# Perceiver kernel on eight cores: residual rows laid by ScalarE, context output by slices, and smaller reorderings

### What is the reference?

```
x = x + cross_attention(n(x), ctx)     # 8 heads of 64, 2048 keys of 384, + bo
x = x + gated_linear_attention(n(x))   # 16 heads, a scan over the 128 rows
x = x + chosen_token_attention(n(x))   # the 64 rows of the highest gate, 16 heads
x = x + one_head_cross_attention(n(x), ctx)   # q, k, v with biases, width 512
x = x + distance_attention(n(x))       # 16 heads of 32, qkv and output projection
x = x + experts(n(x))                  # 16 experts of width 128, relu, sigmoid gate
...
scan:      state = state * g + k v^T ; out = q state
           o = (o - mean(o)) / sqrt(var(o) + 1e-5) ; y = (silu(x Wg + bg) * o) Wo
distance:  dot = q k^T ; dist = q^2 + k^2 - 2 dot + 1e-6 ; score = dot^2 / dist
           (causal mask, softmax over the keys, weighted sum of v)
```

### What does the change do?

- Residual sums of the first cross attention, the scan and the one-head cross attention: a float32r matmul of any two operands opens each half bank (`open_rows`, start of an accumulation), ScalarE then copies the rows of x over what it left (`lay_rows`), and the products accumulate on that.
- Scan: the queries are masked in four instructions, the first two blocks of rows and then the last two, each in two column groups; the third gate tile is projected while the block products are masked, ahead of the weighing, and the fourth right behind the weighing.
- Chosen tokens: the two copies of the selection are made by one instruction; the sum and inverse of the first half of heads come before the copy of the turned probabilities; one `stay_warm` product is taken out.
- One-head cross attention: the last chunk's addition, the turning, the copy and the product with the values' weights go by slices of 128 columns, each slice turned into a bank of its own.
- Distance attention: the dot products are made once; VectorE copies them and adds them to the distance's other terms; turning, copying and weighing of the probabilities go in two halves, the first copied by ScalarE.

```diff
@@ -578,6 +581,10 @@
                     act.wait_ge(xt_ps, XT_COUNT[i] + c)
                     copy(XT[:, 2 * c:2 * c + 2, :], by_tile(XT_BANKS[i][c], 2)).then_inc(xt_ready, 1)
 
+            def lay_rows(i, c, count):
+                act.wait_ge(opened_ps, count)
+                copy(PS[:, ROW_BANKS[i][c], 0:W], X[:, HALVES[c]]).then_inc(laid_done, 1)
@@ -655,6 +662,8 @@
                     take_rinv(n // 2 - 1)
...
                 take_turned(n, 2)
+            lay_rows(1, 0, 1)
+            lay_rows(1, 1, 2)
             take_rinv(HEAD_PAIRS - 1)
@@ -708,9 +717,12 @@
             gate_exp(0, GU01_PS)
             link(gate_exp(1, GU01_PS))
             gate_sigmoid(0)
+            act.wait_ge(x_done, 2)
+            lay_rows(2, 1, 3)
+            gate_exp(2, GU2_PS)
             square_weighed(0)
             square_weighed(1)
-            gate_exp(2, GU2_PS)
+            lay_rows(2, 0, 4)
             inverse_deviation(0)
             link(gate_exp(3, GU3_PS))
@@ -783,8 +795,12 @@
             act.activation(c_weight[:, :], c_nb[:, :], ACT.Exp, scale=-1.0, bias=c_nb_least[:, 0:1]).then_inc(cweight_done, 1)
             take_chunk_hi(2)
             take_chunk_hi(3)
-            act.wait_ge(cot_ps, 1)
-            copy(c_ot[:, :, :], by_tile(5, KC)).then_inc(cot_done, 1)
+            act.wait_ge(bias_added, 2)
+            lay_rows(4, 0, 5)
+            lay_rows(4, 1, 6)
+            for d in range(KC):
+                act.wait_ge(cot_ps, d + 1)
+                copy(c_ot[:, d, :], PS[:, COT_BANKS[d], 0:P]).then_inc(cot_done, 1)
...
-            act.wait_ge(a_ps, ADOT_PS)
-            act.activation(a_d2[:, :, :], by_tile(7, KD), ACT.Square, scale=-0.5).then_inc(a_act, 1)
-            act.wait_ge(a_ps, ADEN_PS)
-            for pair in PAIRS_OF_TILES:
-                link(act.activation(a_inv[:, pair, :], by_tile(2, KD)[:, pair, :], ACT.Ln))
+            act.wait_ge(a_dve, ADOT_DONE)
+            act.activation(a_d2[:, :, :], a_dot[:, :, :], ACT.Square, scale=-0.5).then_inc(a_act, 1)
+            for i, pair in enumerate(PAIRS_OF_TILES):
+                act.wait_ge(aden_done, i + 1)
+                link(act.activation(a_inv[:, pair, :], a_inv[:, pair, :], ACT.Ln))
                 act.activation(a_inv[:, pair, :], a_inv[:, pair, :], ACT.Exp, scale=-1.0).then_inc(ainv_done, 1)
             for m in range(KD):
...
+            act.wait_ge(a_ps, APT0_PS)
+            copy(a_pt[:, 0:2, :], by_tile(0, 2)).then_inc(a_act, 1)
             act.wait_ge(esel_in, 16)
...
-            dve.tensor_tensor(q_masked[:, :, :], q_dec[:, :].unsqueeze(1).to_broadcast([P, HPF, GF * P]),
-                              head16[:, :].unsqueeze(2).to_broadcast([P, HPF, GF * P]), ALU.mult).then_inc(qmask_done, 1)
             dve.wait_ge(g_act, KSC_DONE)
             for i in range(NBLK):
+                if i % 2 == 0:
+                    for f in range(GF):
+                        cols = slice(f * P + BLK * i, f * P + BLK * (i + 2))
+                        dve.tensor_tensor(q_masked[:, :, cols], q_dec[:, cols].unsqueeze(1).to_broadcast([P, HPF, 2 * BLK]),
+                                          head16[:, :].unsqueeze(2).to_broadcast([P, HPF, 2 * BLK]), ALU.mult
+                                          ).then_inc(qmask_done, 1)
                 n = BLK * (i + 1)
                 dve.wait_ge(ek_done, i + 1)
...
-            for i in range(2):
-                dve.tensor_scalar(f_sel[:, i, :], iota_key[:, 0:CAP], rank_gt[:, 0:1], rank_eq[:, 0:1], ALU.subtract,
-                                  ALU.is_equal).then_inc(sel_done, 1)
-
-            dve.wait_ge(sel_done, 2)
+            dve.tensor_scalar(f_sel[:, :, :], iota_key[:, 0:CAP].unsqueeze(1).to_broadcast([P, 2, CAP]), rank_gt[:, 0:1],
+                              rank_eq[:, 0:1], ALU.subtract, ALU.is_equal).then_inc(sel_done, 1)
+            dve.wait_ge(sel_done, 1)
...
             shifted(0, 7)
             shifted(1, 3)
+            dve.wait_ge(fexp_done, 1)
+            sum_inverse(0)
             dve.wait_ge(ft_ps, 1)
             dve.tensor_copy(f_pt[:, 0:2, :], by_tile(0, 2)).then_inc(fpt_dve, 1)
             dve.wait_ge(fexp_done, 2)
-            sum_inverse(0)
             sum_inverse(1)
             scaled_values(0, 4)
             scaled_values(1, 0)
...
-            add_chunk(3).then_inc(co_done, 1)
+            dve.wait_ge(co_ps, NCH)
+            for d in range(KC):
+                dve.scalar_tensor_tensor(c_o[:, tile_cols(d)], PS[:, 4 + NCH - 1, tile_cols(d)], c_weight[:, NCH - 1:NCH],
+                                         c_o[:, tile_cols(d)], ALU.mult, ALU.add).then_inc(co_done, 1)
...
+            dve.wait_ge(a_ps, ADOT_PS)
+            dve.tensor_copy(a_dot[:, :, :], by_tile(7, KD)).then_inc(a_dve, 1)
+            dve.wait_ge(a_dve, ADOT_DONE)
+            dve.wait_ge(a_ps, ADEN_PS)
+            for pair in PAIRS_OF_TILES:
+                dve.tensor_tensor(a_inv[:, pair, :], by_tile(2, KD)[:, pair, :], a_dot[:, pair, :], ALU.add
+                                  ).then_inc(aden_done, 1)
...
                 dve.tensor_tensor(a_p[:, pair, :], a_p[:, pair, :], a_rinv[:, pair].unsqueeze(2).to_broadcast([P, 2, P]),
                                   ALU.mult).then_inc(ap_done, 1)
-            dve.wait_ge(a_ps, AV_PS)
-            dve.tensor_tensor(a_v[:, :], PS[:, 5, :], a_bv[:, :], ALU.add).then_inc(a_dve, 1)
-            dve.wait_ge(a_ps, APT_PS)
-            dve.tensor_copy(a_pt[:, :, :], by_tile(0, KD)).then_inc(a_dve, 1)
+                if i == 0:
+                    dve.wait_ge(a_ps, AV_PS)
+                    dve.tensor_tensor(a_v[:, :], PS[:, 5, :], a_bv[:, :], ALU.add).then_inc(a_dve, 1)
+            dve.wait_ge(a_ps, APT1_PS)
+            dve.tensor_copy(a_pt[:, 2:4, :], by_tile(2, 2)).then_inc(a_dve, 1)
...
+            def open_rows(i, c, spare=ct_hi):
+
+                mm(PS[:, ROW_BANKS[i][c], 0:W], spare[:, 0, 0:P], spare[:, 0, 0:W], True, False).then_inc(opened_ps, 1)
+
             def output_product(slices):
                 if slices[0] == 0:
                     pe.wait_ge(wo_in, 16)
-                    pe.wait_ge(bias_added, 1)
-                    pe.wait_ge(exp_done, NCH * (XH - 1) + 3)
-                    rows_into(1)
+                    pe.wait_ge(laid_done, 2)
...
+                if n == XH - 1:
+                    open_rows(1, 0)
+                    open_rows(1, 1)
@@ -1501,10 +1538,10 @@
             gate_tile(0)
             gate_tile(1).then_inc(g_ps, 1)
             pe.wait_ge(x_done, 2)
-            pe.wait_ge(qmask_done, 1)
             pe.wait_ge(g_act, KSC_DONE)
             for i in range(NBLK):
                 n = BLK * (i + 1)
+                pe.wait_ge(qmask_done, GF * (i // 2 + 1))
@@ -1514,9 +1551,10 @@
                              q_masked[:, :, c:c + BLK], True, True)
                 ins.then_inc(gs_ps, 1)
             pe.wait_ge(gpt_done, NBLK - 2)
-            pe.wait_ge(x_done, 2)
-            rows_into(2, (1,))
+            open_rows(2, 1)
+            gate_tile(2).then_inc(g_ps, 1)
             pe.wait_ge(gpt_done, NBLK)
+            open_rows(2, 0)
...
-            gate_tile(2).then_inc(g_ps, 1)
+            gate_tile(3).then_inc(g_ps, 1)
             pe.wait_ge(own_ready, 4)
             variance(0)
-            gate_tile(3).then_inc(g_ps, 1)
             variance(1)
 
-            rows_into(2, (0,))
+            pe.wait_ge(laid_done, 4)
             pe.wait_ge(gy_done, 1)
             add_product(2, lambda k: gyt[:, k, :], gwo, (0, 1), KD - 1)
...
-            stay_warm(1, 5)
...
+            pe.wait_ge(cpt_dve, NCH)
+            open_rows(4, 0, cx_hi)
+            open_rows(4, 1, cx_hi)
             weigh_chunk(3)
-            pe.wait_ge(bias_added, 2)
-            rows_into(4)
-            pe.wait_ge(co_done, 1)
-            for d in range(KC):
-                ins = turn(PS[:, 5, tile(d)], c_o[:, tile(d)])
-            ins.then_inc(cot_ps, 1)
-            stay_warm(1, 4)
+            def turn_context_output(d):
+                pe.wait_ge(co_done, d + 1)
+                turn(PS[:, COT_BANKS[d], 0:P], c_o[:, tile(d)]).then_inc(cot_ps, 1)
+
+            def add_context_output(d):
+                pe.wait_ge(cot_done, d + 1)
+                add_product(4, lambda d: c_ot[:, d, :], cw_v, (d,), KC - 1)
+
+            turn_context_output(0)
+            turn_context_output(1)
             pe.wait_ge(cwv_in, 16)
-            pe.wait_ge(cot_done, 1)
-            add_product(4, lambda d: c_ot[:, d, :], cw_v, range(KC), KC - 1)
+            pe.wait_ge(laid_done, 6)
+            add_context_output(0)
+            turn_context_output(2)
+            add_context_output(1)
+            add_context_output(2)
...
             ins.then_inc(a_ps, 1)
-            for m in range(KD):
-                mm(PS[:, 2, tile(m)], query(a_qm, m), a_kt[:, m, :], False, False)
             pe.wait_ge(a_act, AK2_DONE)
             mm(PS[:, 2, :], by_head, flat(a_k2[:, :, :]), False, True).then_inc(a_ps, 1)
...
```

(46 more changed lines are left out.)

### What does the profiler show before the change?

One profiled execution on the slowest core, in us unless ns is written; L12 is line 12 of the kernel. 1 busy time (PEld: TensorE's weight loads), 2 busy tenths in 40 slices (PEclk: granted clock), 3 DMA queues, 4 the chain that ended last, 5 costly groups with the idle time before them and its releaser, 6 DMA issues.

```text
span 258.8 us, 4395 instructions; the slowest of 8 cores (257.5 to 258.8 us)
## 1 busy us (share of the span) xinstructions
PE 247.9 (96%) x1773; PEld 201.2 (78%) x1773; DVE 133.1 (51%) x270; ACT 114.1 (44%) x260; POOL 32.2 (12%) x41
## 2 busy tenths in 40 slices
PE   7999999999999999999999989799999999999996
PEld 7778889888887788888878858766698898695662
DVE  0469264646066686767506693636303461527422
ACT  1168456356352777666624428723422420125210
POOL 1000600000000000000732200095311000100000
PEclk9999999999999999999999999999999999999999
DMA  5994700000000400497799870350039599998000
GB/s 133 290 288 38 238 0 4 1 0 0 3 0 0 162 3 0 110 266 276 205 291 232 318 251 9 73 213 0 3 109 339 169 300 292 259 306 303 3 3 11
DMA packets 24035, 35.58 MB, mean 137 GB/s; under 512 B 4208, under 2 KB 10432, under 8 KB 24016
## 3 DMA queue, kind: packets, MB, share of 16 engines
q1 hardware_dynamic: 23584, 34.52, 43.5%
q10 hardware_dynamic: 432, 0.79, 1.0%
HBM read 35.24 MB, written 0.07 MB: 136 GB/s over the span
## 4 chain that ended last, share of the span: by engine, by line
PE 80%; DVE 10%; ACT 3%; DMA 3%; issue 3%; SPq 0%; DVEq 0%; ACTq 0%
PE PS L1243 66%; PE PS L1268 11%; DMA ctx_in<-in_ctx 3%; PE PS L1827 3%; DVE bn L852 1%; DVE gprob_t L1031 1%; DVE XN L860 1%; DVE negmax L904 0%; ACT rstd L583 0%; DVE f_o L1106 0%; DVE mv L854 0%; DVE k_dec L1018 0%; DVE k_dec L1007 0%; DVE xn_own L860 0%; ACT rstd L584 0%
## 5 line engine op out<-in xcount | busy, mean ns | idle before, releaser
L868 DVE TENSOR_TENSOR kst<-PS,kst 64x512 fp32r<-64x512 f32 x32 | 22.0, 688 | 23.4 <-ACT kst L573 22.8
L573 ACT ACTIVATE kst<-PS 64x512 fp32r<-64x512 f32 x32 | 18.9, 592 | 13.2 <-PE PS L1243 12.7
L620 ACT ACTIVATE probs<-PS,negmax 128x512 f32<-128x512 f32 x32 | 21.6, 686 | 4.7 <-DVE negmax L907 4.7
L1243 PE MATMUL PS<-ident 128*128 128x128 f32 x132 | 20.3, 302 | 1.6 <-POOL ident L506 1.6
L1243 PEld LDWEIGHTS PS<-ident 128*128 128x128 f32 x132 | 18.3, 213 | 3.4 <-issue 1.6
L904 DVE TENSOR_REDUCE negmax<-PS 128x1 f32<-128x1024 f32 x16 | 19.2, 1219 | 2.0 <-PE PS L1243 2.0
L1243 PE MATMUL PS<-wkv_hi,ct_hi 128*128 128x512 f32 x48 | 19.1, 397 | 0.0
L1243 PE MATMUL PS<-wkv_lo,ct_hi 128*128 128x512 f32 x48 | 18.7, 390 | 0.0
L1243 PE MATMUL PS<-wkv_hi,ct_lo 128*128 128x512 f32 x48 | 18.7, 390 | 0.0
L1243 PE MATMUL PS<-ct_hi,wkv_hi 128*128 128x512 f32 x48 | 18.0, 396 | 0.3 <-DVE wkv_lo L868 0.2
L1243 PE MATMUL PS<-ct_lo,wkv_hi 128*128 128x512 f32 x48 | 17.9, 394 | 0.0
(11 more groups left out here) (315 smaller groups left out, 488.1 us busy)
## 6 DMA issues: line engine op xcount, KB each, us to landing
e_val<-in_L_ffn_values SPq DMA_DIRECT2D x4, 1024.0 KB, 12.4
cx<-in_ctx SPq DMA_DIRECT2D x2, 1536.0 KB, 10.6
ctx_in<-in_ctx SPq DMA_DIRECT2D x3, 768.0 KB, 8.5
wq_x<-in_L_xattn_Wq SPq DMA_DIRECT2D x1, 1024.0 KB, 13.3
wo_x<-in_L_xattn_Wo SPq DMA_DIRECT2D x1, 1024.0 KB, 6.6
gwv<-in_L_attn_Wv SPq DMA_DIRECT2D x1, 1024.0 KB, 7.7
gwg<-in_L_attn_Wg SPq DMA_DIRECT2D x1, 1024.0 KB, 13.6
gwo<-in_L_attn_Wo SPq DMA_DIRECT2D x1, 1024.0 KB, 15.6
```

What stands on the lines that cost most here:

```text
L573: return act.activation(out_ap, in_ap, ACT.Copy, scale=scale)
L620: act.activation(probs[:, j, :], PS[:, j, :], ACT.Exp, bias=negmax[:, n:n + 1], accum_out=sums[:, n, j:j + 1]).then_inc(exp_done, 1)
L868: return dve.tensor_tensor(out_ap, full, high.bitcast(F32), ALU.subtract)
L1243: return pe.matmul(bank_ap, lhsT, rhs, start=first, stop=last)
```

### How long did it take before?

| what | value |
|---|---|
| time, median of 3 | 260.62 us (260.49 to 260.76) |
| the profiled execution's own time | 260.49 us |
| its span on the slowest core | 258.8 us (cores 257.5 to 258.8) |
| PE busy | 247.9 us (96%) |
| DVE busy | 133.1 us (51%) |
| ACT busy | 114.1 us (44%) |
| granted TensorE clock | 1.0 on seven cores, 0.999 on one |
| chain that ended last | PE 80%, DVE 10%, ACT 3%, DMA 3%, issue 3% |

### What did the forecast say?

One short chain of hand-overs between TensorE and VectorE or ScalarE was taken to set each layer's end. Savings of 0.6 + 0.25 + 0.5 + 0.7 + 1.1 = 3.15 us gave 257.4 us, between 256.5 and 258.6.

### What happened to the run time?

Change in run time: -0.72%.

| what | before | after |
|---|---|---|
| time, median of 4 | 260.62 us (260.49 to 260.76) | 258.71 us (258.60 to 259.05) |
| ratio | | 0.9928, 95% interval 0.9913 to 0.9942 |
| span of the slowest core | 258.8 us | 256.6 us |

The account below looks back on a forecast made before the run.

Parts of the forecast that it names:

- the first sum: Layer 0's first residual sum: two openers at 0.3 us replace float32 matmuls of about 1.0 us, saving 0.6 us.
- the chosen tokens: Chosen tokens: one selection for two saves 0.25 us; earlier sum and inverse plus one dropped matmul save about 0.5 us.
- the dot products made once: Distance attention: half of 1.95 us of products goes, VectorE's copy and additions lie in its place, net 0.3 us.
- the scan nets to zero: Scan: four maskings add 0.3 us to VectorE's chain, the third gate tile in a wait returns about as much; net 0.
- the one-head output: One-head attention's output: turned slice by slice, its products, which began at 217.10, begin about 0.7 us earlier.
- the distance attention's weighing by halves: Distance attention: weighing by halves starts ahead of the 0.69 us copy of all tiles, saving 0.8 us more.
- The way to the other side: Late ScalarE copies and VectorE steps make TensorE wait in three sums and for masked queries: 261.3 us; slower, chance 0.03.

### Why was the prediction right in direction and too high in size?

The change is 1.9 us faster (258.71 against 260.62), where 3.2 were forecast (257.4 us) with a range that ended at 258.6. The main cause of the gain: work was taken off the chain at four places where TensorE or the hand-over to it sets the end. The largest is the first residual sum, with 0.70 us: with its rows laid by TensorE again and all else as changed, the stretch from the third to the last `ot_x` went from 7.41 back to 8.11 us, and no later stretch moved by more than 0.02 (the ratio to the kernel before went from 0.9928 to 0.9951, with intervals that overlap). The chosen tokens gave 0.69, the distance attention 0.56, the one-head attention 0.34. The scan lost 0.36. For the chosen tokens, and for the dot products made once, the cause is read from the stretches and the trace; no run undid these edits.

**Right: the first sum.** Short matmuls that open the banks (openers) and ScalarE's copies in place of the float32 matmuls that laid x: the forecast was 0.6 us, from about 1.0 for two float32 matmuls and an estimate of 0.3 for two openers; measured 0.70, from 0.97 and 0.27. TensorE is the chain here, and ScalarE had the time: its copies end at 127.70 and the product starts at 128.75. On how such a sum comes about, the Trainium skill, page "PSUM — Partial Sum Buffer", section "The four PSUM rules", says that writes of ScalarE and VectorE leave the accumulator's status bits as they are, and that a later matmul adds to what stands there where a matmul has set the bit. This fits the order of opener, ScalarE's copy and product in the trace; the bits themselves no row shows.

**Right: the chosen tokens.** One selection for two, forecast 0.25, gave 0.19; the sum moved into VectorE's free time and one spare matmul less, forecast 0.5, gave 0.50. In the trace each of the two gave about half: 0.26 us up to the first `f_o`, which the sum no longer holds up, and 0.26 from there to the product with `fw_o`, where the spare matmul stood.

**Right: the dot products made once.** Forecast 0.3 net of VectorE's copy and additions; from the layer's `XN` to the first `a_p` the stretch is 0.33 us shorter (12.29 against 12.62), and 0.24 of it is left at the last normalized `a_p`. The rest (4.25 us from the first to the last `a_p` against 4.15) goes to an edit that the forecast gave no price: the addition to `a_v` was moved ahead of the second pair's inverse, which now starts 0.14 us behind ScalarE's exponentials where it was 0.03. No run put that addition back.

**Wrong: the scan nets to zero.** The forecast set the cost of masking the queries in four instructions against the gain of projecting the third gate tile in a wait. The scan lost 0.36 us, in three parts of about 0.12 each.
- Splitting the masked queries into four cost VectorE's chain 0.21 us (14.76 to 14.97 up to the masking of the products; 14.76 again with one instruction), near the 0.3 forecast, and the halves gave 0.09 back behind it. The Trainium skill, page "VectorE: DVE Perf Modes", section "The TRN2 errata — SBUF-src ops pay a fixed extra latency per instruction", says that an instruction pays a fixed cost whatever its size; the trace agrees: the same elements in three more instructions, 0.07 us each (0.21 / 3).
- The third gate tile was forecast to give as much back as the masks cost. It and an opener are longer than the wait they were put into: the weighing started 0.37 us behind the last masking, and 0.06 with the tiles at their old places, 0.31 less. Against these 0.31 the new places of the tiles gave back only 0.08 in the gate's chain, since the place that the fourth tile left was nearly all a wait, and the opener, at its new place, saved the 0.11 that it takes behind the weighing; 0.12 is what the move cost.
- The forecast held that a wait hides most of the saving of the scan's laid rows, which is right, but put nothing down for the openers. One of them is on the chain at either place, for that 0.11 us (with it behind the weighing, 2.12 us from the weighing to the variance against 2.01). With masks and tiles as before and the openers kept, the scan took 23.41 us from its `XN` to the last `gyt`, where it was 23.29. With the rows laid by TensorE at their old places too, the stretch from the first `gprob_t` to the last `gyt` was 8.53 us again, as before the change.

**Wrong: the one-head output, forecast 0.7, measured 0.34.** By turning the output slice by slice, its products were to start 0.7 us earlier; they start 0.45 earlier. The hand-over from the last addition to the first product did shrink by 0.69 us (1.89 to 1.20). The forecast applied this to the start of the products and left out the openers, which stand ahead of the last chunk's products, where TensorE is the chain, and delay that addition by 0.24; and the third slice's turning, which lengthens the products by about 0.11. 0.69 - 0.24 - 0.11 = 0.34. With the rows laid by TensorE again, inside its wait for the addition, this stretch was 0.12 us shorter than in the changed kernel: in this sum the openers and ScalarE's copies do not pay.

**Wrong: the distance attention's weighing by halves, forecast 0.8, measured 0.32.** The forecast was that weighing by halves need not wait for the 0.69 us copy of all tiles; it left out TensorE's own order. On TensorE the weighing of the first pair stands ahead of the turning of the second, so the second pair, ready at 236.27, is turned at 236.76. With the turning put first, the stretch from the last normalized `a_p` to the first `a_ot` went from 2.16 to 1.76 us, and the term from 0.32 to 0.72. The Trainium skill, page "PSUM — Partial Sum Buffer", section "Engine vs sequencer instructions", says that matmuls start and complete in program order; the 0.40 us are the price of that order here.

The missing 1.22 us (3.15 forecast, 1.93 in the stretches) is these three steps: 0.36, 0.36 and 0.48, with 0.02 net in the rest. With the scan as before, the one-head rows laid by TensorE and the second pair turned first, all at once, the kernel took 257.74 us against 260.57, and from the first sum to the end 127.58 us against 128.44: 0.86 less, where the single stretches had promised 0.88.

**The way to the other side did not come.** It was that TensorE would wait for ScalarE's copies in all three sums and for the masked queries (261.3 us, given without a sum). ScalarE's copies were done 1.0, 2.4 and 2.7 us before the products of the three sums, so it is the openers that cost, not the copies; and the products on the masked queries started 0.45 us earlier than before, counted from the layer's `XN` (12.20 against 12.65).

### What carries over to other kernels?

A matmul that sits in a wait costs little or nothing; replacing it by a shorter one that sits on the chain can be a loss. So price each part of such a swap where it will stand: a pair of openers cost 0.27 us where it replaced 0.97 us on the chain, and 0.24 us where the matmuls that it replaced held up the products by only 0.12.

Before work is moved into a wait, set its length against the wait, from the event that lets it start to the event that the next step needs. And when a step is cut into halves, write down the engine's order of all pieces: on an engine that works through its list in order, the piece that stands first holds the others, ready or not (0.40 us here).

A forecast of many small terms is tested best by stretches between landmarks that every core has. They were the same on all cores to within 0.04 us, where the interval of the whole time was about 0.4 us wide on either side.

### What was not expected of the hardware?

Terms of a tenth of a microsecond added up across layers without loss: edits in three layers that came to 0.88 us by single stretches gave 0.86 us together, with the transfers and the other engines in between.
